# Column sums from sums of x, joined logit weights, an earlier mask and idle products in the first phase of a graph-attention layer

## The edit

- The column sums of Wh are no longer summed from copies of Wh: ScalarE sums x over the nodes while it cuts the high parts, GpSimd spreads the sum to 128 columns, and 12 products with W give the column sums once.
- The high and low logit weights stand side by side, so one product has 32 output rows where there were two of 16; `fold` adds the pairs in `node_logits`.
- The fourth chunk is normalised by VectorE and not by ScalarE. All eight pieces of the mask are converted by VectorE ahead of the loop, with `prod` and `rest` lent as room for four of them.
- Weight turns come first and use four banks; logits and logit rows are issued sooner; eight signs and not four are made ahead.
- TensorE has products whose result is not used, at the start and at the end of the block.

```diff
-                        if j >= 4:
-                            sp.wait_ge(a0_read, j - 3)
-                        elif j >= 2:
-                            sp.wait_ge(a0_read_pool, j - 1)
-                        sp.dma_start(adj_in[:, j % 2], adj_tiles[:, j * 2:(j + 1) * 2, 0:CH]).then_inc(adj_in_s[j % 2], 16)
+                        if j >= 6:
+                            sp.wait_ge(a0_read, j - 5)
+                        sp.dma_start(adj_at[j % 6], adj_tiles[:, j * 2:(j + 1) * 2, 0:CH]).then_inc(adj_in_s[j // 4], 16)
...
# GpSimd: w_lo moves up behind chunk 1; its two conversions of the mask go; then
+                    pool.wait_ge(xhi_s, NC * KF)
+                    pool.tensor_tensor(x_sum[:, 0:2, :], x_sum[:, 0:2, :], x_sum[:, 2:4, :], ALU.add).then_inc(sx_s, 1)
...
+                    pool.tensor_tensor(sx_hi, ones[:].unsqueeze(1).broadcast_to([P, KF, P]), x_all, ALU.mult).then_inc(sx_s, 1)
+                    pool.wait_ge(sx_s, 3)
+                    pool.tensor_tensor(sx_lo, x_all, sx_hi.bitcast(F32), ALU.subtract).then_inc(sx_s, 1)
...
# VectorE
                     statistics(3)
                     cut_lo(1)
+                    dve.wait_ge(rstd_s, NC)
+                    dve.wait_ge(xt_s, (NC - 2) * KF)
+                    for t in range(NT - TC, NT):
+                        dve.tensor_scalar(xn[1][:, t % TC, :], xs[:, t, :], mv[:, t, 0:1], rstd[:, t:t + 1], ALU.subtract, ALU.mult).then_inc(xn3_s, 1)
                     cut_lo(2)
+                    convert((0, 1, 2, 3))
                     cut_lo(3)
-                    convert((2,))
+                    convert((4, 5, 6, 7))
...
-                    convert((3,))
...
-                        if t in (1, 3, 5, 7):
-                            convert(((t + 7) // 2,))
...
# ScalarE
-                            act.activation(xt_hi[k][:, f, :], p_x[:, f, :], ACT.Copy).then_inc(xhi_s, 1)
+                            act.activation(xt_hi[k][:, f, :], p_x[:, f, :], ACT.Copy, accum_out=x_sum[:, k, f:f + 1]).then_inc(xhi_s, 1)
...
+                    turned_weight((0, 1, 2, 3))
                     act.wait_ge(w_in, 16)
                     act.activation(w_hi[:], w_raw[:], ACT.Copy).then_inc(whi_s, 1)
-                    turned_weight((0, 1))
                     cut_hi(0)
-                    turned_weight((2, 3))
                     normalise(1)
+                    act.wait_ge(wa_s, 1)
+                    act.activation(wa_hi, p_wa, ACT.Copy).then_inc(wahi_s, 1)
                     cut_hi(1)
                     normalise(2)
...
-                    normalise(3)
...
-                    wh_copy(0)
...
-                            wh_copy(t + 1)
...
-                        if 4 <= t < 4 + NC:
-                            logit_rows(t - 4)
+                        if t in ROWS_AT:
+                            logit_rows(ROWS_AT.index(t))
...
# TensorE
-                        for n, (l, r) in enumerate([(wa_hi, xt_hi), (wa_lo, xt_hi), (wa_hi, xt_lo)]):
+                        for n, x_t in enumerate((xt_hi, xt_lo)):
                             for f in range(KF):
...
-                                mm = pe.matmul(row_bank(k)[0:2 * H, :], l[:, f, :], r[k][:, f, :], start=(n + f == 0), stop=(n == 2 and f == KF - 1))
+                                mm = pe.matmul(row_bank(k)[0:4 * H, :], wa[:, f].rearrange("p a c -> p (a c)"), x_t[k][:, f, :],
+                                               start=(n + f == 0), stop=(n == 1 and f == KF - 1))
...
-                            mm = pe.transpose(p_sd[:, t, :], rows[:, t * P:(t + 1) * P], id_sb[0:2 * H, 0:2 * H])
+                            mm = pe.matmul(p_sd[:, t, :], rows[:, t * P:(t + 1) * P], fold[0:4 * H, :], start=True, stop=True)
...
+                    def column_sum():
...
+                        for n, (l, r) in enumerate([(sx_hi, w_hi), (sx_hi, w_lo), (sx_lo, w_hi)]):
+                            for f in range(KF):
+                                mm = pe.matmul(p_cs[:], l[:, f, :], r[:, f, :], start=(n + f == 0), stop=(n == 2 and f == KF - 1))
+                        mm.then_inc(summed, 1)
+
+                    def idle_products(dst, count):
+
+                        for _ in range(count):
+                            pe.matmul(dst, ones[:].bitcast(BF16)[:, 0:P], s_parts[:].rearrange("p t c -> p (t c)")[:, 0:CH], start=True, stop=True)
...
+                    pe.wait_ge(part_s, 2)
+                    idle_products(p_x[:, 0, :], 26)
                     pe.wait_ge(id_in, 16)
                     pe.wait_ge(w_in, 16)
-                    turn_weight((0, 1))
+                    turn_weight((0, 1, 2, 3))
                     turn(0)
-                    turn_weight((2, 3))
+                    logit_weight()
                     turn(1)
-                    logit_weight()
+                    logits(0)
                     turn(2)
-                    logits(0)
                     logits(1)
                     turn(3)
                     logits(2)
...
+                    column_sum()
+                    for t in range(NT - 4, NT):
+                        pe.wait_ge(prod_s, t + 1)
+                        idle_products(bank(t), 6)
+                    pe.wait_ge(rest_s, NT - 1)
+                    idle_products(bank(NT - 1), 6)
+                    pe.wait_ge(rest_s, NT)
+                    idle_products(bank(NT - 1), 4)
...
# the attention block
-                        for g in range(n == 0, NG):
+                        for g in range(0 if n else 2, NG):
```

More of the change, by code:

```diff
@@ L121, in layer_kernel @@
             a_blocks = sb(lay, "a_blocks", [P, KF, 2, 2])
-            wa_hi = sb(lay, "wa_hi", [P, KF, 2 * H], F32R)
-            wa_lo = sb(lay, "wa_lo", [P, KF, 2 * H], F32R)
+            wa = sb(lay, "wa", [P, KF, 2, 2 * H], F32R)
             id_bf = sb(lay, "id_bf", [P, P], BF16)
@@ L134, in layer_kernel @@
             adj_in = sb(lay, "adj_in", [P, 2, 2, CH])
+            with ExitStack() as lent:
+                sx = sb(lent, "sx", [P, 2, KF, P], F32R)
             spare_adj = sb(lay, "spare_adj", [P, NT * CH // 4])
@@ L152, in layer_kernel @@
             s_rest = sb(lay, "s_rest", [P, 2, NT, H], side="right")
+            x_sum = sb(lay, "x_sum", [P, NC, KF], side="right")
+            fold = sb(lay, "fold", [P, 2 * H], side="right")
         xn = (xn_a, xn_b)
         xt_hi, xt_lo = zip(xt0, xt1, xt2, xt3)
-        rows = spare_adj[0:2 * H, 0:N]
-        wh_ring = spare_adj[:].rearrange("p (r c) -> p r c", c=F)
-        WR = 4
+        rows = spare_adj[0:4 * H, 0:N]
+        wa_hi, wa_lo = wa[:, :, 0], wa[:, :, 1]
+        x_all = x_sum[:, 0, :].unsqueeze(2).broadcast_to([P, KF, P])
+        sx_hi, sx_lo = sx[:, 0], sx[:, 1]
+        adj_at = [adj_in[:, 0], adj_in[:, 1]] + [b[:, i].rearrange("p h s d -> p (h s d)").rearrange("p (j i) -> p j i", j=2) for b in (prod, rest) for i in range(2)]
         layers = [("w2", w2, F1, F2), ("w3", w3, F2, F3), ("gate", gate_w, F, E), ("w4", w4, F3, F), ("w1", w1, F, F1)]
@@ L252, in layer_kernel @@
             adj_in_s, a0_read = [sem("adj_in_s0"), sem("adj_in_s1")], sem("a0_read")
-            a0_read_pool = sem("a0_read_pool")
+            xn3_s = sem("xn3_s")
             const_s, mean_s, var_s, rstd_s, shift_s = (
@@ L263, in layer_kernel @@
             exd_s, exr_s = sem("exd_s"), sem("exr_s")
-            wh_s, copied, prod_s, cut1, rest_s, cut2, cut3 = (
-                sem("wh_p"), sem("copied"), sem("prod_s"), sem("cut1"), sem("rest_p"), sem("cut2"), sem("cut3"))
+            wh_s, sx_s, prod_s, cut1, rest_s, cut2, cut3 = (
+                sem("wh_p"), sem("sx_s"), sem("prod_s"), sem("cut1"), sem("rest_p"), sem("cut2"), sem("cut3"))
             summed, cs_out = sem("summed"), sem("cs_out")
             WB = 2 + KF
-            SIGNS_AT = {13: (0, 1, 2), 14: (3,)}
+            SIGNS_AT = {12: (0, 1), 13: (2, 3), 14: (4, 5), 15: (6, 7)}
+            ROWS_AT = (4, 6, 8, 10)
+            OWN_AT = (2, 6, 8, 10)
             def bank(t):
@@ L276, in row_bank, with weight_bank @@
                 return (p_rows[:], p_wh[:, 0, :], p_wh[:, 1, :], p_rows[:])[k]
+            def weight_bank(b):
+                return (p_wh[:, 0, :], p_wh[:, 1, :], p_rows[:], p_small[:])[b]
             def part(t, i):
@@ L319, in _ @@
                         pool.tensor_tensor(shift[:, here], shift[:, here], rstd[:, here], ALU.mult).then_inc(shift_s, 1)
[L320 to L324, removed]
+                        if k == 1:
+                            pool.wait_ge(whi_s, 1)
+                            pool.tensor_tensor(w_lo[:], w_raw[:], w_hi[:].bitcast(F32), ALU.subtract).then_inc(wlo_s, 1)
                     pool.wait_ge(dmax_s, 1)
                     pool.partition_all_reduce(dtop[:], dmax[:], P, RMAX).then_inc(dtop_s, 1)
+                    pool.wait_ge(xhi_s, NC * KF)
+                    pool.tensor_tensor(x_sum[:, 0:2, :], x_sum[:, 0:2, :], x_sum[:, 2:4, :], ALU.add).then_inc(sx_s, 1)
+                    pool.wait_ge(sx_s, 1)
```

(83 more changed lines are left out.)

## The computation

```python
x = x + gnn(layernorm(x), adj, ...)          # x: 2048 x 512, adj: 2048 x 2048
x = x + moe_ffn(layernorm(x)[None], ...)[0]
# inside gnn: 8 heads of 64
Wh = einsum('nf,hfd->hnd', x, W)
e_src = einsum('hnd,hd->hn', Wh, a1)
e_dst = einsum('hnd,hd->hn', Wh, a2)
e = leaky_relu(e_src[:, :, None] + e_dst[:, None, :], 0.2)
att = softmax(where(adj[None] > 0, e, -9e15))
h = elu(einsum('hnm,hmd->hnd', att, Wh))     # then four dense layers
```

## Where the time went without the edit

| | |
|---|---|
| time, median of 3 runs | 760.83 us (760.73 to 761.01) |
| the profiled execution, its span | 761.83 us, 760.0 us |
| busy: TensorE, VectorE, ScalarE, GpSimd | 676.8, 589.9, 469.7, 219.0 us |
| first block ends, attention starts | about 117.4 us, 117.7 us |
| first Wh product, first `product` on VectorE | 45.94 us, 50.12 us |

### Its profile

One profiled execution on the slowest core, in us unless ns is written; L12 is line 12 of the kernel. 1 busy time (PEld: TensorE's weight loads), 2 busy tenths in 40 slices (PEclk: granted clock), 3 DMA queues, 4 the chain that ended last, 5 costly groups with the idle time before them and its releaser, 6 DMA issues. The chain is left out here.

```text
span 760.0 us, 14825 instructions
## 1 busy us (share of the span) xinstructions
PE 676.8 (89%) x5694; PEld 594.2 (78%) x5695; DVE 589.9 (78%) x949; ACT 469.7 (62%) x780; POOL 219.0 (29%) x202
## 2 busy tenths in 40 slices
PE   3999968999999999999999999799983599999940
PEld 2767726999999999999999999577752378888830
DVE  5569797888889999999989999787879663333376
ACT  3644788988888898889889984555565211111100
POOL 1700000222123123223322332033341356666520
PEclk9799988999999999999999999799996599999975
DMA  9221003101101110111020004961014145545599
GB/s 302 72 84 56 1 0 98 58 30 57 56 30 57 57 56 30 57 56 32 27 68 1 2 2 149 335 247 44 12 65 158 42 153 170 164 163 166 153 385 346
DMA packets 37021, 76.77 MB, mean 101 GB/s; under 512 B 4128, under 2 KB 5408, under 8 KB 36960
## 3 DMA queue, kind: packets, MB, share of 16 engines
q1 hardware_dynamic: 30720, 55.47, 21.2%
q0 software_dynamic: 6240, 20.45, 8.2%
HBM read 57.30 MB, written 18.61 MB: 100 GB/s over the span
## 5 line engine op out<-in xcount | busy, mean ns | idle before, releaser
L875 ACT ACTIVATE sg<-p_s,d_bias 128x512 fp8e4<-128x512 f32 x508 | 296.6, 756 | 40.1 <-PE p_s L1150 40.1
L1277 PE MATMUL p_acc<-uv,sg 128*128 128x195 bf16 x2048 | 257.3, 248 | 0.8 <-DVE sums L948 0.8
L1283 PE MATMUL p_acc<-uv,m 128*128 128x195 bf16 x2048 | 257.2, 248 | 0.0
L1277 PEld LDWEIGHTS p_acc<-uv,sg 128*128 128x128 fp8e4 x2048 | 180.6, 98 | 5.6 <-DVE sums L948 1.4
L1283 PEld LDWEIGHTS p_acc<-uv,m 128*128 128x128 fp8e4 x2048 | 179.9, 97 | 0.3 <-DVE m L937 0.2
L768 POOL TENSOR_TENSOR sums<-sums,scale 128x520 f32<-128x520 f32 x32 | 45.0, 1407 | 333.3 <-DVE sums L948 333.3
L932 DVE SCALAR_TENSOR_TENSOR sg<-sg,adj 128x512 uint32<-128x512 uint32 x128 | 113.6, 888 | 5.2 <-ACT sg L875 4.8
L937 DVE TENSOR_TENSOR m<-sg,adj 128x512 uint32<-128x512 uint32 x128 | 103.2, 807 | 4.4
L1462 ACT ACTIVATE xt_hi<-p_t 128x512 fp32r<-128x512 f32 x39 | 23.3, 598 | 108.5 <-PE p_t L1644 108.5
L948 DVE TENSOR_REDUCE sums<-p_acc 128x130 f32<-128x390 f32 x128 | 69.1, 560 | 23.0 <-PE p_acc L1283 17.4
L1557 DVE TENSOR_TENSOR ring<-p_y,eb_bc 128x512 f32<-128x512 f32 x39 | 27.0, 692 | 70.4 <-issue 41.7
(11 more groups left out here) (256 smaller groups left out, 964.0 us busy)
## 6 DMA issues: line engine op xcount, KB each, us to landing
adj_in<-in_adj_t SPq DMA_DIRECT2D x32, 512.0 KB, 3.6
ew_raw<-in_expert_w SPq DMA_DIRECT2D x8, 1024.0 KB, 14.3
x<-in_x SPq DMA_DIRECT2D x4, 1024.0 KB, 7.6
xn_d<-num SPq DMA_DIRECT2D x4, 1024.0 KB, 4.8
back<-yn_d SPq DMA_DIRECT2D x4, 1024.0 KB, 13.1
back<-yn_d SPq DMA_DIRECT2D x8, 512.0 KB, 10.6
out_x<-x SPq DMA_DIRECT2D x16, 256.0 KB, 5.3
xs<-in_x SPq DMA_DIRECT2D x3, 1024.0 KB, 11.9
```

Of the source, the lines that this page charges most:

```text
L875: act.activation(sg[:, half % RH, g % GH, j, :], p_s[:, n % 2, :], ACT.Sign, bias=d_bias[:, t, h:h + 1], saturate=False).then_inc(sign_don ...
L1277: pe.matmul(p_acc[:, i, DXX // 2:DXX], sg[:, ring, g, j, here], uv[:, first + j, h, 1].rearrange("p k d -> p (k d)"), start=(first + j == ...
L1283: mm = pe.matmul(p_acc[:, i, 0:DXX // 2], m1[:, ring, g, j, here], uv[:, first + j, h, 0].rearrange("p k d -> p (k d)"), start=False, stop ...
```

## On the chip

Change in run time: -0.89%.

The change made the kernel faster, but by less than half of what was forecast: 753.92 us (752.39 to 754.92) against 760.90 us, a ratio of 0.9911 (0.9898 to 0.9925), which is outside the forecast range of 741 to 751 us. Run again beside other kernels it took 756.87 us (753.03 to 759.40) against 760.91, a ratio of 0.9941 (0.9918 to 0.9965); so its times scatter over some 7 us, and a difference of 1 or 2 us between single times is no evidence. The profiled execution took 753.34 us with a span of 751.5 us.

What follows compares the result with a forecast made beforehand. The prediction took VectorE to bound the first phase from the first product on, with time before that going through TensorE. Gains of 7 + 7 + 1.5, some 15.5 us, gave 745.5 us, range 741 to 751.

Steps and rivals of the forecast that it cites:

- The loop: VectorE's stretch over the Wh tiles: four conversions (2.7 us) and most of a 5.1 us wait go, 67.3 to about 60 us.
- contrary case: Wh loop: without column sums TensorE falls to half clock, phase ends near 128 us, kernel near 771 us; slower given 0.03.
- The first product: Before the loop: VectorE's holes filled, logits' copy at about 40 us, then about 3.1 us; near 43 us, 7 us gained.
- The change of phase: Between loop and attention: TensorE kept busy and eight signs ready start attention about 1.5 us sooner than the shift alone.
- The sum: Whole kernel: gains of 7, 7 and 1.5 us add to some 15.5 us.

## Afterwards

### Why the prediction was half right

**The main cause.** The change made the kernel faster, 753.92 us for 760.90, but by 7.0 us and not the forecast 15.5, because in the loop over the 16 tiles of Wh it replaced one wait in an engine's order by its mirror image. Each tile is made by TensorE and then goes round between VectorE and ScalarE. In between, TensorE turns logits into rows (`own_rows`) four times in one PSUM bank, and each turn needs ScalarE to have copied the one before it out. The second to fourth turns now stand behind Wh tiles 6, 8 and 10 in TensorE's order, and need ScalarE's copies, which stand behind its tiles 4, 6 and 8. ScalarE came to the first of these copies at 65.09 us, just as VectorE took up tile 6 (65.14 us), while TensorE had been done with tile 6 since 61.8 us. So it stood 3.94, 1.31 and 2.27 us at these turns, and the next tiles, which needed nothing from them, came late. With only the copies moved to ScalarE's tiles 0, 2, 4 and 6, the round's loop took 60.4 us instead of 65.4, and the kernel 748.21 us. Of the 8.5 us that are missing the loop has 5.1, the way to the first product 2.0 and the change to the attention block 1.4.

**The loop: the size was wrong (7 us forecast, 1.9 measured).** The step said that the loop shrinks from 67.3 to about 60 us, as four conversions leave VectorE and its 5 us of waiting for ScalarE go. Both happened: the wait fell to 0.7 us. But the forecast laid that wait to the copies of Wh, while the trace of before has it as one wait of 4.97 us, at a time when ScalarE stood 5.90 us for a turn that TensorE made too late, behind tile 9. It did not check where the turns went, and so did not see that VectorE would wait 1.75, 0.36 and 2.80 us for TensorE instead. (No run puts the old turns back alone, so what ended the wait of before is read from the trace and not tested.) The 60 us were within reach: the same loop took 60.4 us with the copies moved.

**The clock in the loop.** The forecast's contrary case was TensorE at half clock through the loop, for want of column sums. The granted clock did fall, to 0.50 at 66 to 68 us and 0.56 at 84 to 86, but behind the waits of 3.94 and 2.27 us and for a few products each. With the copies moved, and still without the sixteen column sums, it stayed at 1.00 in the windows at 60 to 70 and 80 to 90 us, until Wh was done; it fell to 0.50 only behind that, where TensorE had idle products that VectorE does not wait for. So the missing work did not cause the lost time. With idle products put into the waits the clock stayed whole and VectorE's three waits fell from 4.9 to 2.0 us: over half of the harm came through the clock, the rest through the wait itself. The Trainium skill, "TensorE: Matmul & The Clock Gate", section "HAM oscillation — how this bites in real kernels", tells of bursts of products that start at the low clock after each wait; the rows at 65.71 to 67.13 us, with products 0.43 us apart after 3.94 us of waiting, agree.

**The first product: 7 us forecast, 5.0 measured.** The holes on VectorE filled as forecast, and the logits' copy came at 40.47 us for a forecast of about 40. The step from there to the first product was mis-sized: 4.6 us, not 3.1, because eight of the twelve products of the first Wh tile came at half clock, 0.43 us apart. With high and low logit weights joined, the two halves of the result have to be added (`fold`): 3.74 us of small products, where turning the rows of the weights apart takes 1.17 us. In all five profiles with the folding the first Wh tile that followed was slow, in the two without it the clock was whole. With the parts apart again the logits were copied at 39.76 us, the first product came at 42.84 us, 3.1 us later as forecast, and the kernel took 751.00 us. So the joined product, counted as a saving of four products per chunk, lost 2.3 us at the first product and some 3 us in the times (753.92 - 751.00; with the copies moved as well, 748.21 - 744.85, in other runs); the forecast never priced the folding. In a second profile of the changed kernel the first product came only at 47.13 us, 3.0 us sooner than before, behind a slow turn of the third chunk.

**The change of phase: 1.5 us forecast, 0.1 measured.** The step said that idle products keep TensorE's clock up until attention starts. From the end of the loop to the third head's reduction it took 34.77 us before and 34.64 after. TensorE stood 1.95 us between the last idle product and attention, and the clock was at 0.50 at 114 to 116 us. Without the idle products at the end it was 34.92 us. In the kernels where the clock was whole there it was 33.0 to 33.3 us, so the 1.5 us exist. With the copies moved, the idle products lasted until 0.30 us before attention, and the clock was whole there, with and without the second edit; with only the parts apart it was whole behind 1.95 us as well, so the length of the wait does not settle it.

**The sum.** With both edits, the copies sooner and the parts apart, the kernel took 744.85 us, 16.1 us below the kernel before; its terms are 7.8, 6.8 and 1.5 us, where 7, 7 and 1.5 were forecast. That the terms come so near is a statement on this repaired kernel; the forecast was for the one without the two edits. The forecast priced what the change removes, and missed the two things it adds: turns of logit rows set too early in TensorE's order, and folding products on the path.

### What to carry to other kernels

When a change moves a small hand-over between two engines, write down for both which tile each has reached at that point, by the times in the trace. Six banks would let TensorE run up to six tiles ahead; here it had tile 6 ready as VectorE took up tile 5 (61.8 and 61.73 us), and the copy that its turn needed came 3.4 us later, when VectorE took up tile 6. An engine that must meet the other like that stands with independent work behind it. A sum of idle time over a group of operations can be one single wait: look at the timeline before laying it to the many small operations beside it. A saving in the number of products must be set against the operation that puts the parts together, with its own duration and place on the path.

### What the runs showed that was not expected

The clock does not follow the length of a wait alone. After 1.95 us without products the start of attention fell to 0.50 in the changed kernel and stayed at 1.00 with the logit weights' parts apart, and the turn of the third chunk took 3.63 us behind a wait of 1.93 us in one profile of the changed kernel, 1.97 us behind 2.46 us in another. The Trainium skill, "TensorE: Matmul & The Clock Gate", section "What's actually happening", says that the number of slow products at the start varies from run to run of one kernel. The same two profiles agree: the 26 idle products at the kernel's start took 7.71 us in the one and 8.45 us in the other. The third chunk's slow turn accounts for part of the 3.6 us between these two spans (755.1 and 751.5 us), some 1.4 us beside a start that was 0.64 us later. What makes up the rest of the changed kernel's scatter, 752.39 to 759.40 us, is not shown; the kernel with the copies sooner stayed within 0.8 us in its four runs.

Long rows of small products were followed by the lower clock, though TensorE was shown busy throughout. The folding is one such row; the 32 products that form the logit weights are another. Behind them the turn of the second chunk took 3.48 us instead of the 1.97 of the two later ones:

```profile
13.63 3.63 PE L547 MATMUL p_small<-a_blocks,w_t 128*128 128x4 f32 x32
17.78 3.48 PE L560 MATMUL p_x<-id_sb,xn_b 128*128 128x128 f32 x16 [0.52 <-DVE xt_lo L361]
```

```profile
18.00:20.00 2.00, 2.00 (x11) 2.00 (x11) 2.00 (x4) 1.85 (x4) 2.00 (x1) 0.50 1.04 364
```

The clock was at 0.50 within 18 to 22 us in all seven profiles with the change, behind waits of 0.20 to 1.06 us, and in the kernel before at 26 to 30 us, behind the same 32 products. So the idle products at the start, which were to have TensorE at the whole clock, did not hold it past the logit weights; what this cost was not tested.

A sum taken by ScalarE during a copy is not free. Each of the sixteen cuts now has a second instruction behind it, and the next cut starts 0.57 us after the one before it instead of some 0.5:

```profile
14.97 0.23 ACT L466 ACTIVATION_READ_ACCUMULATOR xt_hi<-p_x 128x1 f32 x1
```

The forecast left this out. VectorE's low parts, which follow the cuts, took 2.48 us for four as before, so it hardly lengthened the path there.
